# A gated cross-attention layer with a mixture of experts: epsilon as the bias of the roots, transposes of the identity at the start, and another order on five engines

## The edit

- The two epsilons lie in a small tile `eps` that VectorE fills at the start, and ScalarE's roots take them as bias. `ve`, `rv_in` and their three VectorE instructions go. `roots` becomes two instructions. VectorE and ScalarE now wait for the aggregates themselves (`mv_ready`, `mv2_ready`).
- At the start x's second half is issued ahead of the skip weights on ScalarE's queue. VectorE scales and normalises before all three products; ScalarE takes the root before the diagonals, two of which stand ahead of normalising. GpSimd waits for the three products (`kv0_ready` 3) before its own.
- TensorE transposes the identity 48 times into a bank that is free then, ahead of `prepare_T(0)`.
- GpSimd gets the sum of pair 2 as well, and a new order of sums, products, low parts and `count_choices`.
- ScalarE switches to the root's table ahead of `roots(0)`, and `sh_silu(0)` goes ahead of `choice_numbers(0)`.
- VectorE's `norms` is split (`gains` is its second part), and low parts of rows, top four, products of the shared part and placing change their places.
- TensorE does `logits(0)` two units later, `sh_gu(0)` whole behind the last unit, and orders the pieces of the shared part, ranks and slot rows anew.

```diff
@@ -35,6 +35,7 @@
+    WARM = 48
@@ -61,13 +62,13 @@
-        ve, sd, rq, nbq = (sb(n, [P, B]) for n in ("ve", "sd", "rq", "nbq"))
+        sd, rq, nbq = (sb(n, [P, B]) for n in ("sd", "rq", "nbq"))
+        eps = sb("eps", [P, 2])
...
-        rv_in = sb("rv_in", [P, 2, QB])
@@ -177,7 +178,7 @@
-        on_pool = (4, 6, 8, 10, 12, 14)
+        on_pool = (2, 4, 6, 8, 10, 12, 14)
@@ -353,26 +354,27 @@
             add_skip(1)
+            pool.wait_ge(kv0_ready, 3)
             for hc in range(1, HC):
...
             pool.wait_ge(skip_added, HC + 1)
+            sum_units(2)
+            sum_units(4)
             pairs(1, 0, (0, 1, 2))
-            sum_units(4)
+            sum_units(6)
             pairs(1, 1, (0, 1, 2))
-            sum_units(6)
+            sum_units(8)
             pairs(1, 2, (0, 1, 2))
-            pairs(1, 3, (0,))
-            sum_units(8)
-            pairs(1, 3, (1, 2))
+            sum_units(10)
+            pairs(1, 3, (0, 1, 2))
             low_part(0)
-            sum_units(10)
             low_part(1)
+            sum_units(12)
             low_part(2)
             low_part(3)
-            sum_units(12)
+            sum_units(14)
             count_choices(0)
-            sum_units(14)
             scale_rows(0)
@@ -392,20 +394,20 @@
             A = nc.scalar.activation
+            act.dma_start(x_sb[:, GB:QB], x[:, GB:QB]).then_inc(in_x[1], 16)
             act.dma_start(skip_sb[:], skip).then_inc(in_skip, 16)
-            act.dma_start(x_sb[:, GB:QB], x[:, GB:QB]).then_inc(in_x[1], 16)
             bc = lambda ap, n: bass.AP(tensor=ap.tensor, offset=ap.offset, ap=[[0, P], [1, n]])
...
 
-            def diagonal(hc):
-                for h in range(QH * hc, QH * (hc + 1)):
+            def diagonal(heads):
+                for h in heads:
                     A(diag[:, h], ident[:], ACT.Copy, scale=skip_sb[:, h:h + 1]).then_inc(diag_ready, 1)
...
                 gs = slice(QB * g, QB * (g + 1))
-                act.wait_ge(ve_ready, g + 1)
-                A(sd[:, gs], ve[:, gs], ACT.Sqrt).then_inc(sd_ready, 1)
+                act.wait_ge(mv_ready, QB * (g + 1))
+                A(sd[:, gs], mv[:, gs, 1], ACT.Sqrt, bias=eps[:, 0:1]).then_inc(sd_ready, 1)
 
@@ -419,8 +421,10 @@
             def roots(g):
-                act.wait_ge(rv_ask, 2 * (g + 1))
-                A(rv_sd[:], rv_in[:], ACT.Sqrt).then_inc(rv_got, 1)
+                gs = slice(QB * g, QB * (g + 1))
+                act.wait_ge(mv2_ready, QB * (g + 1))
+                A(rv_sd[:, 1], mv2[:, gs, 1], ACT.Sqrt, bias=eps[:, 1:2], scale=1.0 + EPS_RMS).then_inc(rv_got, 1)
+                A(rv_sd[:, 0], mv2[:, gs, 1], ACT.Sqrt, bias=eps[:, 0:1]).then_inc(rv_got, 1)
 
@@ -493,17 +497,16 @@
 
-            act.wait_ge(dve_step, 1)
+            act.wait_ge(dve_step, 3)
             A(primed[:, 1:2], primed[:, 0:1], ACT.Sqrt)
...
             act.wait_ge(in_skip, 16)
-            diagonal(0)
             root(0)
+            diagonal(range(0, 2))
             normalise(0)
-            diagonal(1)
+            diagonal(range(2, QH))
             transposed_out(0)
-            diagonal(2)
-            diagonal(3)
+            diagonal(range(QH, NHEAD))
             root(1)
@@ -513,6 +516,7 @@
             A(wr[:, :, E], wsg[:], ACT.Copy).then_inc(wr_ready, 1)
+            A(primed[:, 1:2], primed[:, 0:1], ACT.Sqrt)
 
@@ -521,9 +525,9 @@
             base(0)
+            sh_silu(0)
             choice_numbers(0)
             ranks_out()
-            sh_silu(0)
             sh_silu(1)
@@ -567,6 +571,8 @@
             step(V.memset(primed[:], 1.0))
+            step(V.memset(eps[:, 0:1], EPS_LN))
+            step(V.memset(eps[:, 1:2], EPS_LN * EPS_RMS))
 
@@ -577,13 +583,12 @@
                 for b in range(gs.start, gs.stop):
-                    step(V.bn_aggr(mv[:, b], stats[:, b]))
-                settle()
-                V.tensor_scalar(ve[:, gs], mv[:, gs, 1], EPS_LN, None, ALU.add).then_inc(ve_ready, 1)
+                    V.bn_aggr(mv[:, b], stats[:, b]).then_inc(mv_ready, 1)
 
...
                 dve.wait_ge(sd_ready, g + 1)
+                dve.wait_ge(mv_ready, QB * (g + 1))
                 step(V.reciprocal(rq[:, gs], sd[:, gs]))
@@ -638,20 +643,21 @@
                 for b in range(gs.start, gs.stop):
-                    step(V.bn_aggr(mv2[:, b], stats2[:, b]))
-                settle()
-                V.tensor_scalar(rv_in[:, 0], mv2[:, gs, 1], EPS_LN, None, ALU.add).then_inc(rv_ask, 1)
-                V.tensor_scalar(rv_in[:, 1], mv2[:, gs, 1], 1.0 + EPS_RMS, EPS_LN * EPS_RMS, ALU.mult, ALU.add).then_inc(rv_ask, 1)
+                    V.bn_aggr(mv2[:, b], stats2[:, b]).then_inc(mv2_ready, 1)
 
...
                 gs = slice(QB * g, QB * (g + 1))
-                dve.wait_ge(rv_got, g + 1)
+                dve.wait_ge(rv_got, 2 * (g + 1))
+                dve.wait_ge(mv2_ready, QB * (g + 1))
                 if g:
...
                                        op1=ALU.mult).then_inc(norm_ready, 1)
+
+            def gains(g):
+                gs = slice(QB * g, QB * (g + 1))
                 step(V.tensor_scalar(b_gain[:], rv[:, 0], tanh_g[:, 1:2], None, ALU.mult))
@@ -784,10 +790,10 @@
             q_ask(0)
+            q_scales(0)
+            normalise()
             dve.wait_ge(in_ctx[0], 16)
             product(V, 0, 0, 0, kv0_ready)
-            q_scales(0)
-            normalise()
             product(V, 0, 0, 1, kv0_ready)
@@ -814,25 +820,28 @@
                         out_ask(0)
-                    if k == 5:
+                    if k == 3:
+                        gains(0)
+                    if k == 6:
                         stage_lo(0)
+                    if k == 7:
                         choose(0)
-                    if k == 7:
-                        sh_mul(0)
             units_sum(PAIRS - 1)
 
-            sh_mul(1)
+            sh_mul(0)
             add_out(2)
...
             out_ask(1)
+            sh_mul(1)
             norms(1)
+            gains(1)
             place(0)
+            choose(1)
             sh_mul(2)
-            choose(1)
+            place(1)
             sh_mul(3)
-            place(1)
             slot_rows()
@@ -880,6 +889,8 @@
             pe.wait_ge(consts, 6)
+            for n in range(WARM):
+                T.transpose(PREP[3][:, 0:P], ident[:], ident[:])
 
@@ -1019,31 +1030,30 @@
                         rows_T(1)
+                    if k == 6:
                         logits(0)
-                    if k == 6:
-                        sh_gu(0, (0,))
-            sh_gu(0, (1,))
-
+
+            sh_gu(0)
+            sh_gu(1, (0,))
             ranks(0)
-            sh_gu(1)
             out_T(2)
             out_T(3)
+            sh_gu(1, (1,))
             sh_gu(2)
-            sh_gu(3)
+            sh_dn(0)
             rows_T(2)
             rows_T(3)
-            sh_dn(0)
+            sh_dn(1)
             logits(1)
-            sh_dn(1)
+            sh_gu(3)
+            ranks(1)
+            sh_dn(2)
             sh_gu(4, (0,))
-            ranks(1)
+            slot_rows(0)
             sh_gu(4, (1,))
-            sh_dn(2)
-            slot_rows(0)
-            sh_gu(5, (0,))
+            sh_dn(3)
             slot_rows(1)
-            sh_gu(5, (1,))
-            sh_dn(3)
+            sh_gu(5)
             sh_dn(4)
...
             def ex_xt(e):

```

More of the change, by code:

```diff
@@ L153, in build @@
             "pool_step consts tanh_ready wr_ready split_hi split_lo")
-        dve_step, ve_ready, sd_ready, rq_ready, q_ready, q_ready_dve, t_in, t_out, t_out_dve, diag_ready, skip_added = sems(
-            "dve_step ve_ready sd_ready rq_ready q_ready q_ready_dve t_in t_out t_out_dve diag_ready skip_added")
+        dve_step, mv_ready, sd_ready, rq_ready, q_ready, q_ready_dve, t_in, t_out, t_out_dve, diag_ready, skip_added = sems(
+            "dve_step mv_ready sd_ready rq_ready q_ready q_ready_dve t_in t_out t_out_dve diag_ready skip_added")
         kv_ready, kv0_ready, unit_done, unit_read, oT_ready, oT_shared, halved, oT_out, x1_ready = sems(
             "kv_ready kv0_ready unit_done unit_read oT_ready oT_shared halved oT_out x1_ready")
-        rv_ask, rv_got, norm_ready, gain_ready, z_ready, base_ready, xnT_out, xnT_ready, logits_done, arg_ready, ex_ready, half_ready = sems(
-            "rv_ask rv_got norm_ready gain_ready z_ready base_ready xnT_out xnT_ready logits_done arg_ready ex_ready half_ready")
+        mv2_ready, rv_got, norm_ready, gain_ready, z_ready, base_ready, xnT_out, xnT_ready, logits_done, arg_ready, ex_ready, half_ready = sems(
+            "mv2_ready rv_got norm_ready gain_ready z_ready base_ready xnT_out xnT_ready logits_done arg_ready ex_ready half_ready")
         chosen_ready, rank_done, tok_hot_ready, k_hot_ready, slot_hot_ready, rows_done, rows_ready, scaled = sems(
```

## The program it belongs to

```python
x = x + tanh(g_xattn[0]) * xattn(ctx, ctx, layernorm(x), ssm_kernel, D, 8)
x = x + tanh(g_ffn[0]) * ffn(layernorm(x), w_norm, w_router, ...)

def xattn(k, v, q, ssm_kernel, D, head_dim):
    kv = einsum('bhil,bhjl->bijhl', k_, v_)
    y = irfft(rfft(kv, n=2 * L) * rfft(ssm_kernel, n=2 * L))[..., :L]
    out = einsum('bijhl,bhil->bjhl', y + kv * D[None, None, None, :, None], q_)
    ...

def ffn(hidden, ...):
    x = w_norm * (xf * rsqrt(mean(xf * xf) + EPS))
    w_topk, sel = top_k(softmax(x @ w_router), K)
    ...
    y = einsum('ecf,efh->ech', silu(g) * u, w_down)
    ...
    sh = silu(x @ sw_gate) * (x @ sw_up) @ sw_down
    return inp + out + sigmoid(x @ w_shared_gate) * sh
```

## The kernel as it stood

| what | value |
|---|---|
| time, median of three runs | 230.39 us (229.17 to 232.63) |
| time of the profiled execution | 231.87 us |
| its span | 229.6 us |
| mean granted clock of TensorE | 0.962 |
| TensorE (PE) busy | 193.3 us, 84% |
| GpSimd (POOL) busy | 125.5 us, 55% |
| VectorE (DVE) busy | 120.4 us, 52% |
| ScalarE (ACT) busy | 81.2 us, 35% |

### Its profile

One profiled execution on the slowest core, in us unless ns is written; L12 is line 12 of the kernel. 1 busy time (PEld: TensorE's weight loads), 2 busy tenths in 40 slices (PEclk: granted clock), 3 DMA queues, 4 the chain that ended last, 5 costly groups with the idle time before them and its releaser, 6 DMA issues.

```text
span 229.6 us, 2959 instructions
## 1 busy us (share of the span) xinstructions
PE 193.3 (84%) x900; PEld 146.8 (64%) x900; DVE 120.4 (52%) x303; ACT 81.2 (35%) x190; POOL 125.5 (55%) x137
## 2 busy tenths in 40 slices
PE   0069699966997999999599879979699999999992
PEld 0046466644776888776377657757377776788861
DVE  1673999999665979541224123222123233036885
ACT  4360247006517386112353324333234443532110
POOL 3599619999974071377367656747656443500000
PEclk9999999999589999999889979999889999999999
DMA  5999998000599702033279887878753111179802
GB/s 136 373 390 358 297 376 314 7 1 1 180 293 315 243 8 94 21 93 114 66 254 279 273 256 247 259 235 295 244 150 113 51 44 52 50 222 349 274 0 91
DMA packets 21261, 42.57 MB, mean 185 GB/s; under 512 B 3078, under 2 KB 14283, under 8 KB 21248
## 3 DMA queue, kind: packets, MB, share of 16 engines
q1 hardware_dynamic: 17600, 34.05, 45.4%
q0 software_dynamic: 3072, 8.08, 11.5%
q10 hardware_dynamic: 576, 0.27, 0.7%
HBM read 32.22 MB, written 10.49 MB: 186 GB/s over the span
## 4 chain that ended last, share of the span: by engine, by line
PE 66%; DVE 17%; issue 7%; another core or an unknown queue 3%; ACT 3%; DMA 3%; DVEq 0%; ACTq 0%
PE banks L1069 14%; PE banks L1090 13%; PE banks L989 11%; PE banks L911 8%; PE banks L1002 7%; PE banks L912 3%; PE banks L1081 3%; PE banks L1057 3%; DMA x_sb<-in_x 3%; DVE oT L623 2%; PE banks L942 2%; DVE prod L615 2%; DVE kv L262 2%; DVE x_sb L860 1%
## 5 line engine op out<-in xcount | busy, mean ns | idle before, releaser
L350 POOL DMA_INDIRECT y_scratch<-toep,row_to x32 | 32.6, 1020 | 31.8 <-ACT toep L494 19.6
L345 POOL DMA_INDIRECT toep<-z_scratch,row_of x32 | 31.4, 982 | 15.3 <-issue 8.5
L765 DVE TENSOR_TENSOR act_u<-act_g,banks 128x176 f32<-128x176 f32 x32 | 10.8, 338 | 48.4 <-ACT act_g L488 32.1
L911 PE MATMUL banks<-kv,toep 128*128 128x384 f32 x64 | 30.0, 554 | 7.0 <-DVE prod L615 5.8
L1069 PE MATMUL banks<-wgu,xeT 128*128 128x352 f32 x80 | 28.6, 483 | 0.2 <-ACT xeT L482 0.2
L1090 PE MATMUL banks<-wdn,toep 88*128 88x256 f32 x80 | 22.4, 404 | 7.5 <-DVE toep L771 5.2
L1090 PEld LDWEIGHTS banks<-wdn,toep 88*128 88x128 f32 x80 | 15.7, 202 | 14.3 <-DVE toep L771 6.8
L771 DVE COPY toep<-banks 88x256 f32<-88x256 f32 x32 | 13.5, 420 | 20.9 <-PE banks L1081 12.7
L1002 PE MATMUL banks<-sdn,sa 128*128 128x256 f32 (+1 forms) x96 | 22.7, 381 | 0.0
L262 POOL TENSOR_TENSOR kv<-ctxT 128x512 f32<-128x512 f32 x21 | 21.8, 1066 | 0.1
L989 PE MATMUL banks<-xs_hi,sgu_hi 128*128 128x512 f32 (+1 forms) x48 | 21.1, 439 | 0.0
(11 more groups left out here) (122 smaller groups left out, 327.1 us busy)
## 6 DMA issues: line engine op xcount, KB each, us to landing
wgu<-in_w_gate_up SPq DMA_DIRECT2D x10, 704.0 KB
kv<-in_w_gate_up SPq DMA_DIRECT2D x6, 704.0 KB
y_scratch<-xnT SPq DMA_DIRECT2D x1, 4096.0 KB, 24.4
kv<-y_scratch SPq DMA_DIRECT2D x8, 512.0 KB, 7.2
wdn<-in_L_ffn_w_down SPq DMA_DIRECT2D x10, 352.0 KB
kv<-in_L_ffn_w_down SPq DMA_DIRECT2D x6, 352.0 KB
toep<-in_L_xattn_ssm_kernel SPq DMA_DIRECT2D x3, 512.0 KB, 8.8
z_scratch<-z SPq DMA_DIRECT2D x2, 512.0 KB, 5.2
```

The lines of the kernel that those rows point to most:

```text
L345: nc.gpsimd.indirect_dma_start(xe[:, e % RX], None, z_dram, bass.IndirectOffsetOnAxis(ap=row_of[:, e:e + 1], axis=0)).then_inc(in_xe[e % R ...
L350: nc.gpsimd.indirect_dma_start(y_dram, bass.IndirectOffsetOnAxis(ap=row_to[:, e:e + 1], axis=0), ye[:, e % RY], None, bounds_check=TOPK * ...
L911: T.matmul(o, toep[:, h, 0:P], pairs, start=True, stop=False)
```

## On the chip

Change in run time: -2.7%.

The changed kernel takes 223.64 us (median of ten runs, 221.95 to 226.12) beside 230.40 for the kernel before on the same chip (ten runs). The ratio is 0.9726, 95% interval 0.9674 to 0.9779: 6.8 us less by the medians. The profiled execution has 223.41 us and a span of 221.4.

A forecast was written before the change was run, and what follows sets the result against it. Half-rate TensorE held up the start and GpSimd bounded 41 to 58 us. Slot rows 8.7 us earlier, less 1.5 lengthening, gave 7.2: 230.39 − 7.2 = 223.2, stated 223.3; own range 220 to 226.5, with rivals (1) and (3) 220 to 230.

The forecast's parts named there:

- ±1.5 and ±2: Uncertainties of the forecast time: ±1.5 us for the slot rows, ±2 us for stalls in the experts' stage.
- The lengthening ahead of the slot rows: Middle: `slot_rows(1)` stands behind `sh_dn(3)`, which waits for `sh_mul(3)` after `place(1)`; +1.5 us, bounds 0 and 3.
- The landing of x: Start: x's later half issued first on ScalarE's queue, 0.44 us earlier; statistics begin at 6.9 instead of 7.35.
- The order on VectorE and GpSimd's wait: Start: GpSimd's wait keeps L262 from running beside normalising; 0.38 us per normalising, 0.68 per product, products end at 11.8.
- The clock: TensorE's start: 48 transposes raise the clock before the units begin; first `prod` 5.8 us ahead of 19.72, at 13.7.
- Rival (1): Start: transposes don't raise TensorE's clock, first `prod` at 18.2 to 19.7, low part at 63.4; 229.4 us, chance 0.18.
- GpSimd's list: From 11.8 to the fourth low part: products, sums, low parts and one `add_skip`, 46.2 to 47.5 us; end taken as 58.7.
- VectorE's moves: VectorE loses sum 2 and L644's 1.68 us; worth 0 to 2.9 us, counted as nothing because GpSimd's list covers it.
- the first shared matmuls: TensorE: `logits` no longer stands late, so `sh_gu(0)` starts at 58.9 instead of 63.13, 4.2 us earlier.
- (2): GpSimd: sums ahead of products starve the second half, low part at 64.7, `sh_gu(0)` 1.6 late; 232.2 us, chance 0.08.
- (3): TensorE's clock falls again around 56 to 60 while waiting for low parts; 2.8 us more, 226.1 us, chance 0.14.

The follow-up runs named there:

- the second execution: The changed kernel again, unaltered, profiled on another chip: 225.28 us, ratio 0.9719 to the kernel before.
- these two executions: Changed kernel with VectorE's product 0 ahead of scales and normalising, 224.95 us; changed kernel without GpSimd's wait for `kv0_ready`, 222.74 us.
- another run: Changed kernel with the skip weights issued ahead of x's half on ScalarE's queue, as before: 227.36 us, one execution.

## Afterwards

### Why the prediction was right, and where its steps were not

**The time.** 223.3 was forecast, 223.64 measured; faster by over 2% had a chance of 0.59. (The forecast's own ±1.5 and ±2 give 219.8 to 226.8, a little wider than the 220 to 226.5 that it states.) The sum along the path came out by its stations: products done at 11.71 (forecast 11.8), first `prod` at 14.07 (13.7), fourth low part at 58.61 (58.7), `sh_gu(0)` at 58.76 (58.9), transposed sums at 64.50 (65.5 to 66), slot rows at 86.11 (87.3), experts 131.0 (130.4). On the profiled executions the change is 8.5 us where 7.2 were forecast. The lengthening ahead of the slot rows was 1.7 (21.6 instead of 19.9) for a forecast of 1.5.

**Start: right end, wrong terms.** The landing of x was put at 0.44 us earlier, the issue slot. VectorE's last wait for x ended 1.8 earlier (2.4 in the second execution), and the two experiments on the issue order show that this swap alone moves the first `prod` by 2.8 to 3.5 us. By luck the mis-sized terms on the other side made up for it: four statistics at once (1.41 instead of 0.75), normalising at 0.59 apiece instead of 0.38, products at 0.81 instead of 0.68. The order on VectorE and GpSimd's wait, which the forecast had as the reason that normalising and products stay short, are worth nothing that these two executions show.

**The clock: right, its worth not shown.** Transposes alone raised it, at about 6.8 us. What the Trainium skill ("TensorE: Matmul & The Clock Gate", Part 4) says, that the fast clock doesn't engage for transposes, isn't borne out here: 0.21 us each before, 0.10 after. They don't always hide ahead of the queries: in the second execution the normalised queries are there at 8.72, and TensorE begins their transposes only at 10.18, behind the 48; the products, which end at 11.21, cover it. Rival (1), priced at 6 us, has the transposes at half rate throughout, so that they hold TensorE until 12.5 to 13.9; no run shows that. Without the transposes the units begin at half rate too, but behind early queries: the first `prod` came at 15.67 (18.2 to 19.7 in the rival), the front lost 1.7 us and the time nothing measurable. In the changed kernel pair 2 had 3.0 us of slack and pair 4 1.1 before GpSimd wanted them, and that took up part of the delay. So units at half rate alone cost far less than the rival's 6 us; what the hold-up behind slow transposes would add was not measured.

**GpSimd's list: right.** It runs from 11.8 to 58.6 without gaps, and its end decides when `sh_gu(0)` begins in the changed kernel. With or without the transposes, x early or late, the interval from the first `sh_gu` to the first expert stays 31.6 to 31.7 us (clock kept: two executions) or 33.2 (clock fallen: four executions).

**VectorE's moves: "I take nothing" was wrong.** The 1.68 us hold-up of L644 was said to be covered by GpSimd's list. It lay on the chain through root, rows and logits, which in the kernel before reached `sh_gu(0)` 4.4 us after that list had ended. The sum didn't suffer, since it has these 4.2 us under the first shared matmuls, but it put them down to the place of the logits. Epsilon as bias alone, with the old place, brought the first `sh_gu` to the end of the list, 4.4 us at the first expert and a ratio of 0.9846. No run puts the two VectorE instructions back into the changed kernel, so what they would cost there isn't shown. The parts don't add up: x early 2.9 and epsilon 4.4, each alone in the kernel before, and 5.2 to 6.3 for the middle's order taken out of the changed one exceed the 8.7 of all together. That fits parts that relieve the same two chains; but each is one execution and holds what the clock did in it, so the shares stay rough.

**The rivals.** (2) didn't come: sums wait 0.1 us. Its mechanism is seen without the 48 transposes, with 1.56 us of waiting. (3) came in one of two profiled executions of the changed kernel and cost 1.5 us, where 2.8 were forecast. Why the clock falls in one execution and not in the other behind the same 2.63 us of waiting stays open.

### What to carry to other kernels

Before you cost a removed stall at nothing because another engine's list covers it, follow the stalled instruction's own chain forward to where it meets that list: a chain that ends 4.4 us after the list is not covered by it, and two chains that end together look like one bound. Here, raising TensorE's clock ahead of time paid only with an order that keeps the idle time behind it short, and was worth only what exceeds the slack of those that wait for its results. A sum that meets the measured time isn't proof of its terms; taking single edits out and putting them in alone showed here that x's landing, the reason for short normalising and the worth of VectorE's moves were wrong.

### What the runs showed of the hardware that was not expected

- An issue slot of 0.44 us on one queue moved the end of the last wait for x by 2.0 to 2.6 us, in both kernels (issued at 0.73 instead of 1.17; SyncE's queue issues its second load at 1.19 in the kernel before). The transfer of 8 KB that changed places with it took 5.4 us to landing instead of 3.9. Why isn't shown.
- Transposes alone raised TensorE's clock behind an idle start: 0.21 us each from 2.3 to 6.6 us, 0.10 from 7.0. Behind idle times of 1.84 and 2.06 us it was at half rate again (granted clock 0.50), and also behind 0.99 and 1.27 us in another run.
- Behind the same 2.63 us of waiting the clock was 0.60 from 58 to 62 us in one execution of a kernel and 1.00 in another of the same kernel.
